# A layer norm's statistics one slot later, and the bound of a batch's values behind the key projection

### Which function is being tuned?

```python
q = einsum('qdh,bcd->bhcq', Q, x) * sq
k = einsum('qdh,bcd->bhcq', K, x) * sq
v = einsum('vdh,bcd->bhcv', V, x) * sv
att = where(causal, einsum('bhcq,bhCq->bhcC', q, k) / d_query, -inf)
y = einsum('bhcC,bhCv->bhcv', softmax(att), v)
z = einsum('dvh,bhcv->bcd', W, y) * (sqrt(d_embed / d_value) / num_heads)
x = layernorm(x + z)
# experts: top-2 gates from softmax(x @ Wg), relu(x @ W1) @ W2 per expert
x = layernorm(x + sum of the two gated experts)
```

### Which lines change?

Two things move. In the slots with a bound, the bound's matmul and its eviction come after the key projection's in every engine's order, where they stood ahead of it; on VectorE the third piece's maxima lie between the old place and the new. And the first layer norms that fall into the slots have their statistics (`spreads`, `moments`), root and normalised tiles one slot later. The waits themselves are the same.

```diff
     def slot_uses(s):
-        return (q_uses(s) + y_uses(s) + z_uses(s) + b_uses(s) + k_uses(s)
+        return (q_uses(s) + y_uses(s) + z_uses(s) + k_uses(s) + b_uses(s)
                 + AFTER_K.get(s, []) + late_uses(s))
...
# GpSimd
-                    if s >= HP + 7 and s % HP == 7 and s < NP - 1:
-                        root(s // HP - 1)
-                    if s >= 2 * HP and s % HP in (0, 1):
-                        normalise(s // HP - 2, (2 * (s % HP), 2 * (s % HP) + 1))
+                    if s >= 2 * HP and s % HP == 0:
+                        root(s // HP - 2)
+                    if s >= 2 * HP and s % HP in (1, 2):
+                        normalise(s // HP - 2, (2 * (s % HP) - 2, 2 * (s % HP) - 1))
...
# VectorE
-                    if s >= HP + 5 and s % HP == 5:
+                    if s >= HP + 6 and s % HP == 6:
                         spreads(s // HP - 1, (0, 1))
-                    if s >= HP + 6 and s % HP == 6:
+                    if s >= HP + 7 and s % HP == 7:
                         spreads(s // HP - 1, (2, 3))
...
-                    for use in b_uses(s):
-                        low(use)
                     if s >= 3:
                         maxima(s, 2)
-                    for use in k_uses(s):
+                    for use in k_uses(s) + b_uses(s):
                         low(use)
...
-                    if s >= HP + 6 and s % HP == 6:
+                    if s >= HP + 7 and s % HP == 7:
                         moments(s // HP - 1)
...
# TensorE
-                    for use in b_uses(s) + k_uses(s):
+                    for use in k_uses(s) + b_uses(s):
                         give(use)
```

### Where does the old version spend its time?

How to read it: one execution, slowest core, us unless ns; L and a number is a source line. 1 busy time by engine, 2 the same in 40 slices (tenths; PEclk the granted TensorE clock), 3 DMA queues, 4 the chain that set the end, 5 groups by cost and what they waited for, 6 DMA issues and landing times.

```text
span 401.4 us, 11229 instructions
## 1 busy us (share of the span) xinstructions
PE 383.6 (96%) x4062; PEld 293.4 (73%) x4062; DVE 331.5 (83%) x943; ACT 292.6 (73%) x557; POOL 306.0 (76%) x298
## 2 busy tenths in 40 slices
PE   7899999999999999999999999999899999999992
PEld 6666677777777777777777777677587888888882
DVE  2698898888899898889989888988849768788774
ACT  2598888898988888998888989889853444444440
POOL 3268768887777779997789998889897528778684
PEclk9999999999999999999999999999999999999997
DMA  7919988999886999997889999798996222242420
GB/s 180 240 32 168 185 144 123 149 170 169 169 150 131 145 162 165 143 182 135 145 138 174 160 173 149 149 194 168 201 177 183 79 78 82 91 117 84 120 93 26
DMA packets 178710, 57.42 MB, mean 143 GB/s; under 512 B 167040, under 2 KB 174208, under 8 KB 178464
## 3 DMA queue, kind: packets, MB, share of 16 engines
q1 hardware_dynamic: 178512, 56.12, 74.6%
q10 hardware_dynamic: 144, 0.59, 0.6%
HBM read 13.64 MB, written 1.11 MB: 37 GB/s over the span
## 4 chain that ended last, share of the span: by engine, by line
PE 53%; POOL 16%; DVE 10%; DMA 8%; ACT 7%; issue 5%; SPq 0%; DVEq 0%; POOLq 0%; ACTq 0%
PE ps_s L372 16%; PE ps_m L372 13%; PE ps_s L1189 9%; POOL ph L519 8%; DMA p_t<-ph 5%; ACT p L701 4%; DVE p L905 4%; PE ps_z L372 3%; PE ps_y L1219 3%; POOL ph L515 2%; PE ps_y L1221 2%; PE ps_y L1220 2%; POOL ph L506 2%; PE ps_m L1229 2%; DVE top_raw L909 2%
## 5 line engine op out<-in xcount | busy, mean ns | idle before, releaser
L519 POOL TENSOR_TENSOR ph<-p,ph 128x896 f16<-128x896 f32 x64 | 121.6, 1900 | 21.9 <-ACT ph L715 15.9
L1189 PE MATMUL ps_s<-kt,qt 64*128 64x128 f32 (+3 forms) x768 | 87.1, 345 | 1.9 <-ACT p L701 0.9
L701 ACT ACTIVATE p<-p,top 128x512 f32<-128x512 f32 (+1 forms) x128 | 78.4, 662 | 13.6 <-DVE top L913 13.5
L803 ACT ACTIVATE qt<-ps_s 128x512 fp32r<-128x512 f32 x64 | 38.2, 597 | 52.4 <-PE ps_s L372 52.2
L1189 PEld LDWEIGHTS ps_s<-kt,qt 64*128 64x128 f32 x768 | 54.9, 185 | 28.6 <-issue 12.0
L905 DVE CUSTOM_DVE_ANT_0 p<-ps_s,mask 128x512 f32<-128x512 f32 (+1 forms) x128 | 74.2, 617 | 0.4 <-PE ps_s L1189 0.2
L1219 PEld LDWEIGHTS ps_y<-v,p_t 128*128 128x128 f16 x640 | 57.3, 97 | 18.9 <-issue 15.4
L1219 PE MATMUL ps_y<-v,p_t 128*128 128x66 f16 x640 | 64.7, 195 | 0.5 <-DMA p_t<-ph 0.2
L1220 PE MATMUL ps_y<-v,p_t 128*128 128x64 f16 x640 | 64.2, 192 | 0.0
L1221 PE MATMUL ps_y<-v,p_t 128*128 128x66 f16 x640 | 64.0, 193 | 0.0
L1041 DVE SCALAR_TENSOR_TENSOR kt<-ps_s,qt 128x512 fp32r<-128x512 f32 x64 | 44.0, 687 | 18.1 <-ACT qt L803 16.5
(11 more groups left out here) (184 smaller groups left out, 802.1 us busy)
## 6 DMA issues: line engine op xcount, KB each, us to landing
c_row<-c_rows SPq DMA_DIRECT2D x32, 256.0 KB, 3.2
x<-in_L_attn_x_dram SPq DMA_DIRECT2D x4, 256.0 KB, 6.3
p_t<-ph SPq DMA_TRANSPOSE x64, 5.7
w_first<-in_L_ffn_W_dram SPq DMA_DIRECT2D x6, 128.0 KB, 3.9
out_dram<-x SPq DMA_DIRECT2D x3, 256.0 KB, 2.5
q_raw<-in_L_attn_Q_dram ACTq DMA_DIRECT2D x1, 512.0 KB, 5.8
k_raw<-in_L_attn_K_dram SPq DMA_DIRECT2D x1, 512.0 KB, 7.4
v_raw<-in_L_attn_V_dram SPq DMA_DIRECT2D x1, 512.0 KB, 5.5
```

The costliest lines, as they stand in the source:

```text
L519: pool.tensor_tensor(ph[:, n % 2, h, 1, cols], p[:, n % 2, h, cols], ph[:, n % 2, h, 0, cols], ALU.subtract).then_inc(lo_23, 1)
L701: nc.scalar.activation(dst, src, ACT.Exp, bias=top[:, n % 2, q, h:h + 1], scale=scale).then_inc(exp_done, 1)
L1189: ins = nc.tensor.matmul(banks[h][:, S_AT[q]:S_AT[q] + w], qt[rows[h], n % 2, a, q * P:w], kt[rows[h], n % 2, c, 0:w], start=i == 0 and q ...
```

### What were the times without the change?

| what | value |
|---|---|
| time, median of 3 runs | 403.04 us (402.7 to 403.61) |
| the profiled execution's own time | 403.28 us |
| its span | 401.4 us |
| TensorE matmul busy | 383.6 us, 96% of the span |
| VectorE busy | 331.5 us, 83% |
| GpSimd busy | 306.0 us, 76% |
| ScalarE busy | 292.6 us, 73% |
| share of the chain that ended last: PE, POOL, DVE, DMA, ACT, issue | 53%, 16%, 10%, 8%, 7%, 5% |
| statistics of one tile on VectorE (28 times, median) | 277 ns |
| root on GpSimd (8 times, median) | 1037 ns |
| one normalised tile on GpSimd (28 times, median) | 796 ns |

### Did it help?

Slower: a run takes 2.7% more time than it did.

The kernel after the change takes 414.46 us (median of 4 runs, 413.87 to 416.03) against 402.99 us (402.7 to 403.61), a ratio of 1.0273 (95% interval 1.025 to 1.0297): 11.5 us slower. The span of the profiled run went from 401.4 to 412.8 us, the mean granted clock of TensorE from 0.994 to 0.982.

The account below looks back on a forecast made before the run. The prediction took TensorE's own list to hold the attention slots for most of their length. Its terms, 2.1 + 2.1 + 1.2 + 0.2 = 5.6 us on 402.99 us, gave 408.6 us, range 405.8 to 410.4 us.

Parts of the forecast that it names:

- The halt: Second head's value product on TensorE waits for the bound's late eviction, about 2.25 us after the scores end; 2.1 us counted in slots 5 and 13.
- scores that come earlier: Third piece's scores on TensorE, no longer behind the bound's matmul, come a little earlier and may return 0.1 to 0.3 us.
- the sum: Slots 5, 13 and 21 plus the layer norm's statistics: 2.1 + 2.1 + 1.2 + 0.2 = 5.6 us lost.
- The third slot's delay: In slot 21 the chain goes on over GpSimd, which was behind, so part of the delay disappears; 1.2 us counted.
- The terms of the three halts: Losses counted for TensorE's standstill in slots 5, 13 and 21: 2.1, 2.1 and 1.2 us.
- statistics entering the last attention slot: Last batch's layer norm statistics enter slot 31 on VectorE, ahead of the gates; 0.2 us lost counted for the layer norm's shift.
- The way to no loss: Halts use only TensorE's later waits, slots 13 and 21 give back 1 us: 402.0 us; faster 0.05, within 0.2% 0.04.

### Why was the prediction wrong?

The direction and the standstill of TensorE were foreseen, the slower work behind it was not: 408.6 us was forecast in a range of 405.8 to 410.4, and 414.46 was measured.

**The main cause.** In slots 5, 13 and 21, the three with a bound, the moved bound makes TensorE stand still for 2.36 us each ahead of the second head's product with the values. That product starts 5.3 us later in all; then TensorE works for a while at half its clock, which takes another 4.3 us of the 11.5. With the bound's new place alone, and the layer norm as before, the kernel took 413.96 us, 2.48% more than before (2.12% to 2.83%); the layer norm's shift alone cost 0.2% (-0.01% to 0.41%).

**The halt was forecast, and somewhat over-sized.** The forecast read from the trace that the value product waits for the bound's eviction (VectorE's read of the bound), that this eviction would come behind the third piece's maxima and the keys' low half, about 2.25 us after the third piece's scores end, and that TensorE would lose 2.1 us per slot. The trace after shows that wait: the eviction ends 2.21 us after those scores in slot 13 (137.90 against 135.69 us), and TensorE idles 2.36 us each time. But the forecast gave back only 0.1 to 0.3 us for scores that come earlier, no longer behind the bound's matmul. In slot 13 they start 0.52 us earlier (134.72 - 3.40 against 131.84), and the product had begun 0.15 us after the scores' end before the change too. So the product starts later by 1.93, 1.69 and 1.70 us in slots 5, 13 and 21, once the delay gathered before each slot is taken off (66.68 + 0.05 - 64.80, 138.05 - 3.40 - 132.96 and 210.95 - 7.69 - 201.56). The Trainium skill, page PSUM — Partial Sum Buffer, section PSUM bank collisions raise a hardware error, has the rule to guard the accumulators by bank and group of 32 partitions, not by address. It bears on why a two-column bound can hold up a product that writes other columns; the trace agrees as far as it shows such a wait, and no run here left it out.

**The clock was left out of the sum; this is the step that failed.** The forecast moved the work behind the halt as it was. But that work, from the product to the next slot's scores, took 3.91 us in slot 13 against 2.45 before, 4.02 against 2.47 in slot 5 and 3.75 against 2.45 in slot 21, together 4.3 us more: the granted clock stood at 0.50 in the stretch from 139.12 to 142.03 us and at 1.00 ahead of the halt. When the halts were filled with 19 transposes each, with the wait for the bound in its place, the clock stayed at 1.00 and the kernel took 410.56 us, 1.63% over the one before instead of 2.73%. So about 4.4 us of the 11.5 are the clock. The Trainium skill, page TensorE: Matmul & The Clock Gate, section Part 1: The HAM clock gate, says that the clock has two levels, 1.2 and 2.4 GHz, set by how busy the engine has been; the trace agrees, with 0.50 and 1.00 in the windows.

**The third slot's delay was not absorbed.** The forecast counted 1.2 us instead of 2.1 in slot 21, because the chain of waits goes on there over GpSimd, which was taken to be behind. The slot lost 2.99 us, 1.70 by the product's later start and 1.30 by the clock, and none of it came back: VectorE's joining of the first maxima, which each slot has once, is 10.68 us late in slot 22 and 10.86 in slot 31. In the kernel before the slots behind this one lasted 8.47, 8.26, 8.25 and 8.25 us, from one joining to the next, and slots 7 to 10, in which the chain lay on TensorE, lasted 8.25 or 8.26 us too. GpSimd hardly trailed TensorE there; as these lengths read, the chain shows one of two paths of nearly equal length. The terms of the three halts, 2.1, 2.1 and 1.2 us, add up to 5.4, and the measured delays of the product to 5.3. That they agree is luck: the first two were too large and the third too small.

**The layer norm's shift was put down to the wrong place.** The forecast counted 0.2 us for statistics entering the last attention slot. The trace shows 1.13 us lost in slot 20 instead, which has no bound: two normalised tiles (1.57 us) and a weight split (1.29 us) now fall into one slot of GpSimd, slot 18, and the transposing DMA behind them lands late. With GpSimd's part moved alone slot 20 lost 1.03 us, so that part makes the loss; that it does so by the crowded slot is read from the timelines. Part of it is returned in slots 13 and 21, whose halts are 0.3 us shorter than with the bound's place alone. The statistics in slot 31 hold up nothing as far as the first matmul of the experts, which starts 10.84 us later (298.14 against 287.30 us). The difference of spans, 11.4 us, is about 0.6 us more; what adds it in the experts is open.

**The way to no loss did not come about.** It supposed that the halts would use up later waits of TensorE. From slot 6 to slot 13 the delay stays within 0.03 us (3.43 to 3.40 us): the slots have nothing to give back.

### What carries over to other kernels?

Moving a small eviction behind larger ones on one engine is a change to every engine that waits for it: look up who waits, and what now stands ahead of it in the in-order list. A halt of TensorE can cost twice, as the wait and as slower work behind it (here 5.3 and 4.3 us for three halts of 2.36 us), and both have to be looked for; filling a halt with throw-away matmuls separates the two. A path that the chain of waits names is not proof of slack on the others: compare the length of the same stage where another engine leads.

### What did the hardware show that was not expected?

- The clock does not fall when TensorE stops, but late in the halt or behind it, and not at the same place each time. In slot 13 it is still 1.00 in the window of the halt (135.70 to 138.00 us) and 0.82 on the mean of the product that follows (138.05 to 139.12); in slot 5 it is 1.00 in the product's first 0.32 us and 0.52 in the next 1.00; in slot 21 it is 1.00 up to 210.40 us and 0.50 in the last half microsecond of the halt. In all three most of the lowered clock falls on work that has to be done.
- A halt of 2.36 us came with this fall in all three slots (0.58, 0.59 and 0.62 on the mean from the product to the next scores), and again in the kernel with the bound's place alone (0.58, 0.58 and 0.60 behind 2.36, 2.66 and 2.67 us).
- Nineteen transposes of the identity (2.29 us), whose results nobody reads, kept the clock at 1.00 through the same stretch.
